# Second mask a group sooner, recurrence results of batches 4 to 7 a step later, prologue loads on two DMA queues

### What does this kernel compute?

```python
x = x + tanh(g_xattn[0]) * L0_xattn(ctx, ctx, layernorm(x), ssm_kernel, D, 8)
#   kv = einsum('bhil,bhjl->bijhl', k, v); y = causal_conv(kv, ssm_kernel)
#   out = einsum('bijhl,bhil->bjhl', y + kv * D, q)
x = x + tanh(g_ffn[0]) * L0_ffn(layernorm(x), ...)
#   scores = sigmoid(x @ w_gate); top 6 of 64, w = w / w.sum()
#   an expert takes its first 128 tokens; h = silu(g) * v; out = shared + sum(w * (h @ w_down))
x = x + tanh(g_xattn[1]) * wkv(time_decay, time_first, k=layernorm(x), v=ctx)
#   y_t = (e1 * aa + e2 * v_t) / (e1 * bb + e2), with aa and bb carried from row to row
x = x + tanh(g_ffn[1]) * L1_ffn(layernorm(x), ...)
#   scores = softmax(x @ gate_weight.T); top 2 of 8, normalized; silu(g) * u; + shared
```

### Which lines change?

The first two windows of taps, the first half of the context and the small vectors are loaded on ScalarE's queue; the windows of heads 2 and 3 are read with the D term already in them, so only heads 0 and 1 are patched by VectorE, and two of its three products go to GpSimd. The mask of step 1 is chosen at group 5 of step 0 instead of group 6. For pairs 2 and 3 the reciprocals stand at group 6, behind the addition of the down projections, and quotient, transpose and addition of the result stand in the step behind (step 5 group 0, step 6 group 1); steps 5 and 6 take layer norm, logits and mask of the next step a group later.

```diff
-Z_DVE = ((0, 0), (0, 1), (1, 0))
-PATCHED = 2
+Z_DVE = ((0, 1),)
+PATCHED = 1
...
-FIRST = {"stats": 2, "norm": 4, "logits": 5, "best": 6, "chosen": 6, "places": 7, "weights": 8, "gT": 8}
+FIRST = {"stats": 2, "norm": 4, "logits": 5, "best": 5, "chosen": 5, "places": 7, "weights": 8, "gT": 8}
 LAYER1 = {"stats": 0, "norm": 2, "logits": 3, "best": 4, "chosen": 4, "places": 5, "weights": 9, "gT": 6}
+LAYER1_LATE = {"norm": 3, "logits": 4, "best": 5, "chosen": 5, "places": 5, "weights": 9, "gT": 6}
...
-WKV1 = {"kT": 0, "values": 1, "scan_b": 1, "scan_a": 2, "inv0": 3, "inv1": 4, "divided": 6, "y": 6, "stats2": 6}
-WKV1_LAST = {"kT": 1, "values": 2, "scan_b": 2, "scan_a": 3, "inv0": 4, "inv1": 6}
-LAST_Y = (NPAIR + 2, 0)
+WKV1 = {"kT": 0, "values": 1, "scan_b": 1, "scan_a": 2, "inv0": 3, "inv1": 6, "stats2": 6}
+WKV1_LAST = {"kT": 1, "values": 2, "scan_b": 2, "scan_a": 3, "inv0": 6, "inv1": 6}
+Y_BEHIND = {(NPAIR + 1, 0): 2, (NPAIR + 2, 1): 3}
...
-    return FIRST if m == 0 else LATER if m < NPAIR - 1 else LAYER1
+    return FIRST if m == 0 else LATER if m < NPAIR - 1 else LAYER1 if m <= NPAIR else LAYER1_LATE
...
             sp.dma_start(padded[:], conv_pad).then_inc(pad_in, 16)
             x_half(0)
-            sp.dma_start(small[:], small_d).then_inc(small_in, 16)
-            sp.dma_start(cr0[:, 0], ctx_rev[:, 0, 0]).then_inc(ctx_in[0], 16)
-            windows(0, 2, toep_in[0])
             sp.dma_start(cr0[:, 1], ctx_rev[:, 0, 1]).then_inc(ctx_in[1], 16)
-            windows(2, 2, toep_in[1])
             x_half(1)
             sp.wait_ge(taps_out, 16)
+            windows(2, 2, toep_in[1])
             windows(4, 4, toep_in[2])
...
+            z_of(0)
             rstd_q(0)
             rstd_q(1)
...
-                if (m, g) == LAST_Y:
-                    divided(NPAIR - 1)
-                if 0 < m < STEPS - 1 and g == at["stats"]:
+                if m > NPAIR and g == 0 and m - 3 < NPAIR:
+                    divided(m - 3)
+                if 0 < m <= NPAIR and g == at["stats"] or (m, g) in Y_BEHIND:
                     rstd(m + 1)
-                if 0 <= p < NPAIR - 1 and g == rec["divided"]:
+                if 0 <= p < 2 and g == rec["divided"]:
                     divided(p)
...
+            plain = bass.AP(conv_pad.tensor, 0, [[1, P], [PADROW, 2], [1, 2 * P]])
+            act.dma_start(tz[:, 0:2], plain).then_inc(toep_in[0], 16)
+            act.dma_start(cr0[:, 0], ctx_rev[:, 0, 0]).then_inc(ctx_in[0], 16)
+            act.dma_start(small[:], small_d).then_inc(small_in, 16)
             act.wait_ge(with_d, 1)
             act.dma_start(taps_d, padded[:, 0:3 * P]).then_inc(taps_out, 16)
...
-                if (m, g) == LAST_Y:
-                    yT(NPAIR - 1)
+                if (m, g) in Y_BEHIND:
+                    yT(Y_BEHIND[m, g])
...
-                if q < QN and 0 <= p < NPAIR - 1 and g == QS[m + 1] - QS[m] - 1:
+                if q < QN and 0 <= p < 2 and g == QS[m + 1] - QS[m] - 1:
                     yT(p)
...
             patch(0)
-            dve.wait_ge(ctx_in[0], 16)
-            outer(dve, 0, 0, z_dve)
             dve.wait_ge(ctx_in[1], 16)
             outer(dve, 0, 1, z_dve)
-            patch(1)
-            outer(dve, 1, 0, z_dve)
             stats_q(1)
...
-                    if m > 0 and g == at["stats"] and (m, g) != LAST_Y:
+                    if 0 < m <= NPAIR and g == at["stats"]:
                         stats(n)
                 act_of(q)
-                if (m, g) == LAST_Y:
-                    add_y(NPAIR - 1)
+                if (m, g) in Y_BEHIND:
+                    add_y(Y_BEHIND[m, g])
                     stats(n)
...
+                if 1 <= m <= NPAIR and g == rec["stats2"]:
+                    stats2(m - 1)
                 if 0 <= p < NPAIR:
...
-                    if p < NPAIR - 1 and g == rec["y"]:
+                    if p < 2 and g == rec["y"]:
                         add_y(p)
-                if 1 <= m <= NPAIR and g == rec["stats2"]:
-                    stats2(m - 1)
```

More of the change, by code:

```diff
@@ L405, in windows @@
             def windows(first, n, signal):
[L406 to L409, removed]
+                src = bass.AP(taps_d.tensor, first * (3 * P), [[1, P], [3 * P, n], [1, 2 * P]])
                 sp.dma_start(tz[:, first:first + n], src).then_inc(signal, 16)
@@ L861, in conv @@
                 elif v < HPAIRS:
-                    pe.wait_ge(toep_in[2 if hp < 4 else 3], 16)
+                    pe.wait_ge(toep_in[1 if hp < 2 else 2 if hp < 4 else 3], 16)
                 by_vector = z_by_vector(v, t)
```

### Where does the old version spend its time?

The page is one execution under the profiler, slowest core; times in us unless marked ns, Lnnn a source line. Parts: engine busy times, 40 slices in busy tenths (PEclk is TensorE's granted clock), DMA queues, the critical chain, the costliest instruction groups (busy, mean ns, idle before and its releaser), DMA issues.

```text
span 351.4 us, 6931 instructions
## 1 busy us (share of the span) xinstructions
PE 329.7 (94%) x2596; PEld 320.6 (91%) x2596; DVE 219.8 (63%) x441; ACT 167.5 (48%) x284; POOL 222.3 (63%) x223
## 2 busy tenths in 40 slices
PE   0999999995999999999999999998989799999996
PEld 0788789995999999999999999998989799999996
DVE  3999997567372656987588663878148733522353
ACT  2460294541256249643776449563775236332222
POOL 3698799993997366927496667987674443324210
PEclk9999999998799999999999999999999999999999
DMA  6996000217333203221246641213021122031200
GB/s 196 374 415 258 0 2 0 86 44 253 114 97 85 62 0 99 63 60 32 72 148 187 209 143 49 62 60 70 11 59 33 60 60 65 17 103 39 53 30 30
DMA packets 25712, 33.38 MB, mean 95 GB/s; under 512 B 3984, under 2 KB 22352, under 8 KB 25680
## 3 DMA queue, kind: packets, MB, share of 16 engines
q1 hardware_dynamic: 25648, 32.93, 30.1%
q10 hardware_dynamic: 32, 0.02, 0.0%
HBM read 31.57 MB, written 1.37 MB: 94 GB/s over the span
## 4 chain that ended last, share of the span: by engine, by line
PE 73%; issue 7%; DVE 7%; POOL 6%; ACT 5%; DMA 1%; SPq 0%; DVEq 0%; ACTq 0%; POOLq 0%
PE U L974 36%; PE DN L1007 21%; PE U L880 3%; PE U L882 3%; PE U L883 3%; PE M L843 3%; POOL hT_lo L575 2%; DMA tz<-in_conv_pad 1%; PE DN L880 1%; PE DN L882 1%; PE DN L883 1%; PE M L927 1%; POOL xT_lo L557 1%; ACT hT_hi L784 1%; DVE sil L1249 1%
## 5 line engine op out<-in xcount | busy, mean ns | idle before, releaser
L974 PE MATMUL U<-xT_hi,w_hi 128*128 128x256 f32 x488 | 128.2, 285 | 0.0
L974 PE MATMUL U<-xT_hi,w_lo 128*128 128x256 f32 x488 | 126.2, 281 | 0.0
L575 POOL TENSOR_TENSOR hT_lo<-av,hT_hi 128x512 fp32r<-128x512 f32 x55 | 75.4, 1371 | 61.9 <-ACT hT_hi L784 61.7
L974 PE MATMUL U<-xT_lo,w_hi 128*128 128x256 f32 x488 | 97.2, 281 | 0.0
L974 PEld LDWEIGHTS U<-xT_hi,w_hi 128*128 128x128 f32 x488 | 92.7, 190 | 0.6
L974 PEld LDWEIGHTS U<-xT_hi,w_lo 128*128 128x128 f32 x488 | 92.7, 190 | 0.2
L974 PEld LDWEIGHTS U<-xT_lo,w_hi 128*128 128x128 f32 x488 | 74.8, 189 | 0.0
L784 ACT ACTIVATE hT_hi<-av 128x512 fp32r<-128x512 f32 x60 | 37.9, 632 | 70.7 <-PE DN L1007 70.5
L1007 PE MATMUL DN<-w_hi,hT_hi 128*128 128x256 f32 (+1 forms) x248 | 65.0, 294 | 2.5 <-DVE xs L1264 2.5
L1249 DVE TENSOR_TENSOR sil<-G,U 128x512 f32<-128x512 f32 x44 | 30.0, 681 | 56.0 <-PE U L974 55.8
L1007 PE MATMUL DN<-w_lo,hT_hi 128*128 128x256 f32 (+1 forms) x248 | 62.4, 284 | 0.0
(11 more groups left out here) (145 smaller groups left out, 467.4 us busy)
## 6 DMA issues: line engine op xcount, KB each, us to landing
G<-gate_rows SPq DMA_DIRECT2D x136, 64.0 KB, 2.0
w_raw<-in_w SPq DMA_DIRECT2D x8, 800.0 KB, 14.2
w_raw<-in_w SPq DMA_DIRECT2D x10, 512.0 KB, 3.9
G<-gate_rows SPq DMA_DIRECT2D x16, 128.0 KB, 3.1
xs<-in_x SPq DMA_DIRECT2D x2, 512.0 KB, 5.5
tz<-taps_with_d SPq DMA_DIRECT2D x1, 1024.0 KB, 9.7
ct<-in_ctx_t SPq DMA_DIRECT2D x4, 256.0 KB, 4.9
out_x<-xs SPq DMA_DIRECT2D x8, 128.0 KB, 1.8
```

Of the source, the lines that this page charges most:

```text
L575: pool.tensor_tensor(hT_lo[:, q % 2], av[:, q % AVR], hT_hi[:, q % 2].bitcast(F32), ALU.subtract).then_inc(hT_lo_ok, 1)
L974: mm = pe.matmul(dst, w[:, col + t * step:col + t * step + P], xp[:, n % 2, t, :], start=(i == 0), stop=(i == len(parts) - 1))
```

### How long did it take before?

| what | value |
|---|---|
| median of 3 runs | 353.69 us (352.68 to 353.93) |
| the profiled execution's own time | 353.46 us |
| its span | 351.4 us |
| TensorE matmuls busy | 329.7 us (94%) |
| VectorE busy | 219.8 us (63%) |
| GpSimd busy | 222.3 us (63%) |
| ScalarE busy | 167.5 us (48%) |

### What was expected?

The prediction took TensorE to bound the kernel, so only waits or low-clock stretches could be won. Prologue, second mask and recurrence gave 353.7 - 1.3 - 4.2 - 1.2 = 347.0 us, between 344.8 and 350.9.

### Faster or slower?

Slower: a run takes 2.0% more time than it did.

The changed kernel takes 360.13 us (median of 4 runs, 359.81 to 361.22), the kernel before 353.40 us in the runs beside it. The ratio is 1.0197 with a 95% interval of 1.0168 to 1.0227: slower by 6.7 us, where 347.0 us was forecast.

The account below looks back on a forecast made before the run.

Parts of the forecast that it names:

- 1.3 were counted as won: Prologue: an earlier patch, with the first convolution right behind it near 7.9 us, was to save 1.3 us.
- 4.2 were counted: Second mask: begun a group sooner, it was to save 4.2 us, called the likeliest case.
- 1.2 were counted: Recurrence: additions ahead of the reciprocals, less an allowance for later gates, were to save 1.2 us.
- the mask's parts, 1.3 and 3.2: Second mask: 1.3 us of TensorE's wait go; 3.2 us more from the clock staying high, at two chances in three.
- 2.5 us of additions less twice 0.8: Recurrence: most of TensorE's 2.5 us wait for two additions goes; 0.8 us allowed each time for the later gates' mask.
- TensorE bounds this kernel, so only a wait or a stretch at the low clock can be won: Whole kernel: outside a few waits TensorE runs without a pause, so only waits or low-clock stretches can be won.
- The mask's work takes 5.2 us and, a group sooner, is done at 81.8 us: Second mask: its 5.2 us of work starts where the last sums end, at 76.59, so it comes at about 81.8.
- The first down projection then waits for the activation and both additions, until 83.8; the wait, in two pieces, leaves the clock up: Second mask: the wait ends about 83.8 instead of 85.1, 1.3 us less; two shorter waits probably keep the clock high, 3.2 us.
- The patch of the windows begins 0.9 us sooner, the convolution near 7.9 us; if the input lands later, part is lost: Prologue: windows on a second queue and a product on GpSimd start the first convolution sooner, counted as 1.3 us.
- Most of the 2.5 us of waits for additions goes; the later gates return 0.8 us each: Recurrence: reciprocals placed behind the additions remove most of the wait; gates' masks a group later cost 0.8 us each; 1.2 counted.
- The strongest way to a slower kernel: waits in the last steps while the low clock stays, 356 us: Batches 4 to 7: later masks and results make TensorE wait 3 us in each of two steps, at 356 us.
- 0.05 for any slower outcome: Whole kernel: chance of 0.05 for slower, beside 0.83 for faster by over 0.5% and 0.12 for within 0.5%.

### Why was the prediction wrong?

- **The outcome.** 347.0 us was forecast and 360.13 measured, against 353.40 before. The main cause is that each of the three parts moved work to where something else holds it up: VectorE's work beside GpSimd's or behind other work of VectorE, and the load of x beside other transfers. Each cost time on top of the other two. With the mask's group alone put back the kernel took 357.1 us, with the recurrence alone put back 357.0, with the loads alone on one queue again 357.6. By positions on TensorE's time line the changed kernel lost 2.4 us at the start, where 1.3 were counted as won, 2.2 around the mask, where 4.2 were counted, and 2.8 in the recurrence, where 1.2 were counted. Against the kernels with one part put back, the second queue costs 1.3 to 2.5 us, the mask's group 2.5 to 3.3, of which about 1 is that the clock was low for less time in that run than in the kernel before, and the recurrence 2.8. The differences of whole times are no finer than about 1 us. Two terms of the sum do not follow from its own working either: the mask's parts, 1.3 and 3.2, make 4.5 and not 4.2, and 2.5 us of additions less twice 0.8 leave at most 0.9 and not 1.2. The two slips cancel.

- **TensorE bounds this kernel, so only a wait or a stretch at the low clock can be won.** Right, and the loss came by the same door: of the 7.5 us of the profiled spans, 2.3 are matmuls made longer by the clock (busy 332.0 us after and 329.7 before), the rest is waits.

- **The mask's work takes 5.2 us and, a group sooner, is done at 81.8 us.** This step failed, and it is the largest: 4.2 us were counted on it. The 5.2 us were read as the length of the work, but 2.07 of them were one addition of 128 x 128 elements that waited: it ended at 81.54 us, and GpSimd's unbroken run of SBUF-to-SBUF operations at 81.45. Begun a group sooner, the same addition took 5.19 us, again to the end of the run (84.15 against 84.06). The mask was done at 87.65 us, 14.2 us behind the first logits of step 1, where it had been 13.7. With the one added on ScalarE instead, so that VectorE began with a reciprocal, TensorE's wait for the mask fell from 4.1 to 0.6 us, the stretch around the mask became 3.9 us shorter and the kernel took 355.5 us. So the hold is shown as the cause, and not the order alone. The addition in the form with two tensors was held as long, 5.13 us. Even without the hold on the addition the stretch was only 1.7 us shorter than in the kernel before, of the 4.2 counted: the clock stayed up, but TensorE waited 1.7 us for the additions and 1.5 for the gates instead, and idled 5.0 us in all against 4.1. That part of the sum, 1.3 us of waits gone, failed as well.
  The Trainium skill, "SBUF — State Buffer", section "Who interferes with whom", states that GpSimd and VectorE share one pair of SBUF ports. It names a VectorE operation with two SBUF inputs, or one in a two-port mode such as `tensor_scalar` can enter, as what contends, and says that the second to issue "fully blocks". The trace agrees on which forms are held, the reciprocal not among them (0.95 us beside GpSimd's run). It differs in the length: the addition was held for 5.19 us, past the ends of several GpSimd instructions of 1.3 to 1.9 us, until the run ended.

- **The first down projection then waits for the activation and both additions, until 83.8; the wait, in two pieces, leaves the clock up.** That the additions would follow the mask and be waited for was right: 1.6 us. The rest hung on the early mask. TensorE waited 4.1 and 1.6 us and had 1.05 us of matmuls between 83.0 and 89.7; then the granted clock was 0.50, its level of 1.2 GHz, to 93 us. With the mask at its old group the single wait was 3.6 us, and the kernel took 357.1 us. With waits of 0.6 and 1.7 us, in the kernel in which ScalarE adds the one, the clock did stay at 1.00.

- **The patch of the windows begins 0.9 us sooner, the convolution near 7.9 us; if the input lands later, part is lost.** The condition was named and its size missed. The transfers on the second queue share the DMA engines with the one of x: VectorE's first statistics, ahead of the patch, started at 8.28 us instead of 4.63 and the first convolution at 11.42 instead of 9.44. With the loads on one queue again they started at 5.21 and 9.35. There the other part of the forecast failed too: the product given to GpSimd held an instruction of VectorE for 1.01 us, and x still came 0.6 us later, so even without the second queue nothing was won at the start.
  The Trainium skill, "DMA: Bandwidth & Descriptors", section "Issuing engines are not separate DMA queues", says that transfers from all engines run on the same 16 DMA engines and interleave, so that a second issuing engine saves only the time to issue. The trace agrees: issues of about 0.45 us each were spared on one queue, and the input came 3.0 to 3.6 us later than in the kernel before.

- **Most of the 2.5 us of waits for additions goes; the later gates return 0.8 us each.** The first half was right, the waits are gone. The second left out a cost and mis-sized another. The reciprocals came behind the statistics of the next pair as well, whose smallest instruction waited for GpSimd (0.96 us), and TensorE then waited 2.3 us for the quotient, of which the sum had nothing. The gates cost 2.0 and 0.5 us. Behind these waits the clock fell to 0.69 for 5.5 us and to 0.72 for 6 us. Against it, with the whole recurrence part put back, the additions' waits returned at 2.7 us and the last stretch was still 2.8 us shorter. With only the gates put back, waits of the same size came for other operands (1.5 and 1.3 us). That kernel and the one in which ScalarE adds the one, with the gates late, both at full clock, needed 114.5 us for the stretch, against 116.0 at the partly lower clock and 113.2 with the recurrence as before. So some 1.5 us of the loss are the clock and 1.3 the new order of results. Which of the moved results makes the 1.3 us was not tried.

- **The strongest way to a slower kernel: waits in the last steps while the low clock stays, 356 us.** This was seen rightly in kind, for the wait of 2.3 us for the quotient, that of 2.0 for the gates and the low clock behind each are of this sort. It lacked the prologue and the hold on the mask, and 0.05 for any slower outcome was far too little: each of the three parts lost time.

### What carries over to other kernels?

Before moving an instruction, compare its duration with that of the same instruction elsewhere in the trace. The addition of 128 x 128 elements took 0.22 us in one step of the kernel before and 2.07 us in the step that was changed: it had a wait inside, and moving it sooner lengthened that to 5.19 us. Look at what GpSimd does at the new place, and move the held operation to an engine or a form that is not held. A load that must come first was not helped here by issuing others beside it on a second queue, and whatever is taken from ahead of an instruction stands behind it, for the next waiter to find.

### What did the runs show that was not expected?

In these runs an operation of VectorE held by GpSimd was not let in between two GpSimd instructions that followed each other without a pause: the held operations took 5.19, 5.13, 2.14 and 2.09 us in four kernels, each ending within about 0.15 us of the end of GpSimd's run. Even instructions of 128 x 2 elements were held, for 0.96 and 1.01 us.

The same wait of TensorE does not always cost the clock. The 2.29 us for the quotient were followed by a granted clock of 0.69 in the changed kernel, and by 1.00 when only the gates were put back. In the kernel in which ScalarE adds the one, with the same order of recurrence and gates as the changed one, a wait of 2.30 us was followed by 1.00 too. In the changed kernel:

```profile
250.50:256.00 5.50, 5.46 (x34) 5.46 (x34) 2.00 (x7) 0.33 (x1) 1.73 (x4) 0.69 0.05 18
```

What decides between the two was not tried.
